# A gated linear attention stage in two sub-chunks of 64 tokens a tile

## The edit

A tile of 128 tokens is handled as two sub-chunks of 64 tokens. There are 6 levels instead of 7, and each level runs over all heads at once. A level's scores are, per group, two products of 64 columns, one for each sub-chunk, which write the partitions 0 to 63 and 64 to 127 of one bank. VectorE raises the queries of all heads (before, half of them were raised on GpSimd); GpSimd raises all the keys in one instruction. The diagonal comes from 4 products of 512 columns of q*k with a block of ones, and `att` has half the columns. A state in the middle of the tile (`state_mid`) is formed before each `attend`, for which the transposes of k and the products of the first two batches' states are moved ahead in the tile. In the last tile the transposes of x1 come after the attends. Removed lines that the kernel above shows are left out in longer runs.

```diff
-LEVELS = 7
+SUB = 64
+NSUB = C // SUB
+LEVELS = 6
...
+        bank_lev = [bank_x] + [bank_s[l % 2] for l in range(LEVELS - 1)]
...
-        att = a_("att", [P, G, 2, C])
-        state = a_("state", [P, G, 2, HV])
+        att = a_("att", [P, G, 2, SUB])
+        state = a_("state", [P, NSUB, G, HV])
...
-            def level(t, l, first=False):
+            def level(t, l):
                 s = 1 << l
...
+                pe.wait_ge(q_ready, t * NQ + HP + l)
+                if l == 0:
+                    pe.wait_ge(g_out, t * NG + 7)
+                else:
+                    pe.wait_ge(k_ready, t * LEVELS + l)
+                    if l < 3:
+                        pe.wait_ge(diag_out, t + 1)
                     else:
...
+                        pe.wait_ge(lev_out, t * LEVELS + l - 1)
                 for g in range(G):
-                    last = nc.tensor.matmul(ps[:, bank_x, 2 * g:2 * g + 2], qk[:, g, :], select,
-                                            start=True, stop=True)
+                    for c in range(NSUB):
+                        right = q2[:, g, :, sub(c)].rearrange("p h (n s) -> p h n s", s=2 * s)[:, :, :, s:2 * s]
+                        last = nc.tensor.matmul(ps[sub(c), bank_lev[l], g * SUB:(g + 1) * SUB], k[:, g, sub(c)],
+                                                right, start=True, stop=True)
+                last.then_inc(lev_done, 1)
+            def diag(t, first):
+                wait_alone(pe, qk_ready, t + 1)
+                if not first:
+                    wait_alone(pe, st_out, t * B)
+                for c in range(NSUB):
+                    for par in range(2):
+                        last = nc.tensor.matmul(ps[sub(c), bank_s[par], :], ones[head(par), :],
+                                                qk[head(par), :, sub(c)], start=True, stop=True)
                 last.then_inc(diag_done, 1)
...
             def transpose_k(t):
                 for hp in range(HP):
-                    pe.wait_ge(lev_out, t * NL + NL - HP + hp + 1)
-                    pe.wait_ge(k_ready, t * NL + NL - HP + hp + 1)
+                    pe.wait_ge(lev_out, t * LEVELS + LEVELS - 1 + hp)
+                    pe.wait_ge(k_ready, t * LEVELS + LEVELS)
                     for b in range(B):
                         g = hp * B + b
-                        last = nc.tensor.transpose(ps[:, bank_s[hp], b * P:(b + 1) * P], k[:, g, :], ident)
+                        last = nc.tensor.transpose(ps[:, bank_s[1 - hp], b * P:(b + 1) * P], k[:, g, :], ident)
                     last.then_inc(kt_done, 1)
             def attend(t, b, first):
                 if b == 0:
...
+                    pe.wait_ge(q_ready, t * NQ + NQ)
+                    pe.wait_ge(lev_out, t * LEVELS + LEVELS)
+                    if not first:
                         pe.wait_ge(y_out, t * B)
-                        pe.wait_ge(st_out, t * B)
                 if b >= 2:
                     pe.wait_ge(o_out, t * B + b - 1)
...
+                pe.wait_ge(st_mid, t * B + b + 1)
+                for h in range(H):
+                    g, par = (h // 2) * B + b, h % 2
+                    for c in range(NSUB):
+                        nc.tensor.matmul(ps[sub(c), bank_o[b % 2], h * HV:(h + 1) * HV], q2[:, g, par, sub(c)],
+                                         state[:, c, g, :], start=h == 0, stop=False, skip_group_check=True)
+                for h in range(H):
+                    g, par = (h // 2) * B + b, h % 2
+                    for c in range(NSUB):
+                        last = nc.tensor.matmul(ps[sub(c), bank_o[b % 2], h * HV:(h + 1) * HV],
+                                                att[sub(c), g, par, :], v[sub(c), b, h * HV:(h + 1) * HV],
+                                                start=False, stop=True, skip_group_check=True)
                 last.then_inc(o_done, 1)
-            def new_state(t, b):
...
+            def new_state(t, half):
+                if half == 0:
+                    wait_alone(pe, kt_out, t * HP + HP)
+                    wait_alone(pe, g_out, g_vg(t, 3) + 1)
+                else:
+                    wait_alone(pe, st_out, t * B + 2)
+                for b in range(*HALVES[half]):
+                    for hp in range(HP):
+                        g = hp * B + b
+                        for par in range(2):
+                            h = 2 * hp + par
+                            for c in range(NSUB):
+                                last = nc.tensor.matmul(
+                                    ps[head(par), bank_s[c], (b % 2) * 2 * HV + hp * HV:(b % 2) * 2 * HV + (hp + 1) * HV],
+                                    kt[sub(c), g, head(par)], v[sub(c), b, h * HV:(h + 1) * HV], start=True, stop=True)
                 last.then_inc(st_done, 1)
...
-                level(t, 6)
+                transpose_k(t)
                 token_group(t, 6)
+                new_state(t, 0)
                 token_group(t, 7)
...
                 nxt = lambda j: feature_group(g_next(t, j), j, t + 1)
                 attend(t, 0, first)
+                if last:
+                    attend(t, 1, first)
+                    new_state(t, 1)
+                    attend(t, 2, first)
+                    attend(t, 3, first)
+                    transpose_x1(lambda b, c: x1[:, b * D + c * P:b * D + (c + 1) * P])
+                    return
                 pe.wait_ge(x_split, t + 2)
                 nxt(0)
-                new_state(t, 0)
                 attend(t, 1, first)
                 nxt(1)
                 nxt(2)
                 new_state(t, 1)
                 attend(t, 2, first)
                 nxt(3)
-                new_state(t, 2)
                 attend(t, 3, first)
                 nxt(4)
-                new_state(t, 3)
                 nxt(5)
                 nxt(6)
...
-                for b in range(1, 4):
-                    gate_out(t, b)
+                gate_out(t, 1)
+                for hp in range(HP):
+                    act.wait_ge(kt_done, t * HP + hp + 1)
+                    nc.scalar.activation(kt[:, half(hp), :].rearrange("p b c -> p (b c)"),
+                                         ps[:, bank_s[1 - hp], :], ACT.Copy).then_inc(kt_out, 1)
+                gate_out(t, 2)
+                gate_out(t, 3)
                 if not first:
                     act.wait_ge(ln_in, t)
                     nc.scalar.activation(sdev, vare, ACT.Sqrt).then_inc(ln_root, 1)
                 if last:
-                    x1_hi(0)
                     for b in range(B):
                         square(t, b)
+                    x1_hi(0)
                     return
...
             def raise_q(t, l):
                 s = 1 << l
                 n = C // (2 * s)
-                dve.wait_ge(q_ready[0], t * NQ + l + 1)
+                dve.wait_ge(q_ready, t * NQ + HP + l)
                 if l:
                     dve.wait_ge(tot_ready, t * LEVELS + l)
                 for par in range(2):
...
+                    rows = head(par)
+                    left = total(l)[rows].rearrange("p g (n two) -> p g n two", two=2)[:, :, :, 0:1]
+                    right = q2[rows, :, par, :].rearrange("p g (n s) -> p g n s", s=2 * s)[:, :, :, s:2 * s]
+                    op = nc.vector.tensor_tensor(right, right, left.to_broadcast([HK, G, n, s]), ALU.mult)
+                op.then_inc(q_ready, 1)
+            def scores_out(t, l):
                 s = 1 << l
...
+                n = SUB // (2 * s)
+                dst = att[:].rearrange("p g h (n s) -> p (g h) n s", s=2 * s)[:, :, :, s:2 * s]
+                src = ps[:, bank_lev[l], :].rearrange("p (g n s) -> p g n s", n=n, s=s)
+                msk = masks[:, l, :].bitcast(I32).rearrange("p (o n s) -> p o n s", o=1, s=s)
+                if l == 0:
+                    wait_alone(dve, diag_out, t + 1)
+                else:
+                    wait_alone(dve, lev_out, t * LEVELS + l)
+                nc.vector.copy_predicated(dst, msk.to_broadcast([P, 2 * G, n, s]), src).then_inc(lev_out, 1)
+            def level(t, l):
+                dve.wait_ge(lev_done, t * LEVELS + l + 1)
+                raise_q(t, l)
+                if l == 0:
+                    diagonal(t)
+                scores_out(t, l)
             def diagonal(t):
-                dve.wait_ge(lev_out, t * NL + HP)
                 wait_alone(dve, diag_done, t + 1)
...
+                src = ps[:, bank_s[0]:bank_s[1] + 1, :].rearrange("p h (g c) -> p h g c", c=SUB)
+                msk = eye.bitcast(I32).rearrange("p (o q c) -> p o q c", o=1, q=1)
+                nc.vector.copy_predicated(att[:].rearrange("p g h c -> p h g c"),
+                                          msk.to_broadcast([P, 2, G, SUB]), src).then_inc(diag_out, 1)
             def inverse_roots(t):
                 dve.wait_ge(rms_root, t + 1)
...
-            def state_out(t, b):
...
+            def state_mid(t, b):
+                dve.wait_ge(st_done, t * 2 + b // 2 + 1)
                 if b == 0:
```

(126 more changed lines are left out.)

33 lines of the change are left out of this document (7 added, 26 removed).

## The program it belongs to

```python
q = (x @ Wq) * 64 ** -0.5; k = x @ Wk; v = x @ Wv        # 4 heads, 64 wide; v 128 wide
g = log_sigmoid(x @ gk_w1 @ gk_w2 + gk_b) / 16
def step(S, inp):                                         # one token; S is [64, 128] per head and batch
    qt, kt, vt, gt = inp
    S = jnp.exp(gt)[:, None] * S + kt[:, None] * vt[None, :]
    return (S, qt @ S)
o = o * rsqrt(mean(o * o, -1) + EPS) * rms_w              # per head
x = layernorm(x + (o * silu(x @ Wg)) @ Wo)
h = silu(lin(x, w1)) * lin(x, w2)                         # 256 -> 1024
h = gelu(lin(h, h1)); h = gelu(lin(h, h2))                # 1024 -> 1024, exact gelu
x = layernorm(x + lin(h, w3))                             # 1024 -> 256
```

## Where the time went without the edit

| | before |
|---|---|
| median of 3 runs | 1173.99 us (1171.64 to 1174.23) |
| profiled execution, its own time | 1172.27 us |
| its span in the profile | 1170.5 us |
| TensorE matmuls, busy | 1107.5 us (95%) |
| VectorE, busy | 735.6 us (63%) |
| ScalarE, busy | 449.9 us (38%) |
| GpSimd, busy | 223.4 us (19%) |
| TensorE share of the chain that ended last | 70% |
| VectorE share of that chain | 17% |

### Profiler output for the unedited kernel

The page is one execution under the profiler, slowest core; times in us unless marked ns, Lnnn a source line. Parts: engine busy times, 40 slices in busy tenths (PEclk is TensorE's granted clock), DMA queues, the critical chain, the costliest instruction groups (busy, mean ns, idle before and its releaser), DMA issues.

```text
span 1170.5 us, 17370 instructions
## 1 busy us (share of the span) xinstructions
PE 1107.5 (95%) x5984; PEld 952.6 (81%) x5984; DVE 735.6 (63%) x1326; ACT 449.9 (38%) x726; POOL 223.4 (19%) x304
## 2 busy tenths in 40 slices
PE   7889899998989898889999999999999999999997
PEld 4778787888878787778888888888888888888886
DVE  7778888888888888774363373453553643734634
ACT  3163636364545445343142251151341431512411
POOL 3725262525253534400000000000000000000000
PEclk8899989898989898999999999999999999999999
DMA  7175202020101011250000000000000000000000
GB/s 248 41 270 182 86 0 85 0 85 0 55 30 55 30 43 29 95 234 1 1 1 19 1 18 0 0 18 0 0 18 0 0 18 0 8 10 0 19 1 20
DMA packets 16943, 50.23 MB, mean 43 GB/s; under 512 B 1744, under 2 KB 10384, under 8 KB 16144
## 3 DMA queue, kind: packets, MB, share of 16 engines
q1 hardware_dynamic: 16912, 49.81, 12.3%
HBM read 45.62 MB, written 15.73 MB: 52 GB/s over the span
## 4 chain that ended last, share of the span: by engine, by line
PE 70%; DVE 17%; issue 6%; ACT 5%; SPq 1%; DMA 1%; DVEq 0%; POOL 0%; ACTq 0%; POOLq 0%
PE ps L603 49%; PE ps L388 8%; PE ps L440 5%; PE ps L681 5%; DVE att L958 4%; DVE state L1047 2%; DVE q L922 2%; DVE q L937 2%; DVE att L965 1%; DVE small L1033 1%; ACT rounded L779 1%; ACT gl L705 1%; PE ps L500 1%; PE ps L501 1%; DVE rounded L1071 1%
## 5 line engine op out<-in xcount | busy, mean ns | idle before, releaser
L862 ACT ACTIVATE hf<-ps,scales 128x512 f32<-128x512 f32 x128 | 88.0, 688 | 342.6 <-PE ps L603 342.5
L603 PE MATMUL ps<-ha_hi,wh1r 128*128 128x512 f32 x512 | 200.1, 391 | 0.0
L603 PE MATMUL ps<-ha_lo,wh1r 128*128 128x512 f32 x512 | 199.4, 389 | 0.0
L603 PE MATMUL ps<-hb_lo,wh2r 128*128 128x512 f32 x512 | 199.2, 389 | 0.0
L603 PE MATMUL ps<-hb_hi,wh2r 128*128 128x512 f32 x512 | 199.2, 389 | 0.0
L440 PE MATMUL ps<-q,k 128*128 128x128 f32 x896 | 125.3, 294 | 31.8 <-DVE q L922 18.9
L440 PEld LDWEIGHTS ps<-q,k 128*128 128x128 f32 x896 | 119.3, 207 | 43.6 <-DVE q L922 20.4
L1180 DVE CAST ha_hi<-hf 128x512 fp32r<-128x512 f32 x64 | 27.4, 428 | 158.2 <-ACT hf L862 158.2
L603 PEld LDWEIGHTS ps<-ha_hi,wh1r 128*128 128x128 f32 x512 | 96.1, 188 | 22.6 <-issue 2.0
L603 PEld LDWEIGHTS ps<-hb_lo,wh2r 128*128 128x128 f32 x512 | 96.1, 188 | 20.0
L603 PEld LDWEIGHTS ps<-hb_hi,wh2r 128*128 128x128 f32 x512 | 96.1, 188 | 19.9
(11 more groups left out here) (141 smaller groups left out, 2125.5 us busy)
## 6 DMA issues: line engine op xcount, KB each, us to landing
stage<-dw SPq DMA_DIRECT2D x32, 352.0 KB, 3.0
dw<-in_wh SPq DMA_DIRECT2D x2, 4096.0 KB, 27.9
xs<-in_xT SPq DMA_DIRECT2D x8, 512.0 KB, 3.8
xtok<-in_x SPq DMA_DIRECT2D x8, 512.0 KB, 3.6
wh1r<-dw SPq DMA_DIRECT2D x1, 4096.0 KB, 12.4
wh2r<-dw SPq DMA_DIRECT2D x1, 4096.0 KB, 12.1
out<-x SPq DMA_DIRECT2D x7, 512.0 KB, 2.9
dw<-in_w SPq DMA_DIRECT2D x1, 3072.0 KB, 15.8
```

The costliest lines, as they stand in the source:

```text
L603: last = nc.tensor.matmul(dst, as_is(w[:, c, m * P:(m + 1) * P]), as_is(half[:, c, :]), start=c == 0 and half is h_hi, stop=c == n - 1 and ...
L862: nc.scalar.activation(hf[:, m % 2, :], ps[:, m % 4, :], ACT.Gelu, scale=scales[:, layer + 1, m:m + 1]).then_inc(gelu_done, 1)
```

## Measured

Slower: a run takes 2.6% more time than it did.

| | before | after |
|---|---|---|
| median | 1174.11 us (1171.64 to 1174.23, 4 runs) | 1203.16 us (1202.42 to 1206.54, 4 runs) |
| span of the profiled execution | 1170.5 us | 1200.9 us |
| TensorE matmuls, busy | 1107.5 us | 1073.3 us |
| VectorE, busy | 735.6 us | 705.5 us |
| GpSimd, busy | 223.4 us | 132.2 us |

The ratio is 1.0259, 95% interval 1.0244 to 1.0274. All three engines of the recurrence have less to do, and the kernel takes 29 us longer.

What follows compares the result with a forecast made beforehand. TensorE and VectorE were taken to share the attention tile's limit, so only shortening both counts. Net 3 us a tile saved 18 over six tiles, first and last tiles cancelling at 4: 1174 - 18 = 1156 us, range 1130 to 1192.

Steps and rivals of the forecast that it cites:

- +2.5 us a tile: First attend waits for the middle state behind VectorE work; TensorE idles about 4 us; net cost 2.5 us a tile.
- the transposes that moved away: Transposes leaving the stretch before the first attend, subtracted from the new wait to give +2.5 us a tile.
- My reading of the clock: TensorE, after a 2.67 us idle: eight matmuls in 2.08 us, where sixteen took 1.95, read as the lower clock.
- The levels on TensorE: A level falls from 1.95 to 1.2 us if column halves overlap, saving 6 us a tile with the dropped level.
- My way to a slower kernel: Column halves don't overlap: each attend costs 1.95 us more, tiles grow 5 us, ending about 1208 us; slower overall 0.26.
- The levels' stretch: Attention stretch in which the levels run: shrinks from 37.5 to about 32 us, as both engines lose work.
- The raise: VectorE takes over GpSimd's half of raising the queries: 12 pieces of 64x512, about 11 us a tile, estimated.
- The last tile: Middle states and the transposes of x1 now stand in line there, giving back 4 us.
- The first tile: Start of the attention stage: gives about 4 us more gain, beyond the 18 us over six tiles.
- The feed-forward stage, taken as untouched: The feed-forward half, over half of the span, is untouched by the change.

## Afterwards

### Why the prediction was wrong

I had forecast 1156 us and a gain of 18; measured were 1203.16 us and a loss of 29, outside the range of 1130 to 1192.

**The main cause.** The middle state stands in VectorE's in-order list behind the split of the next x, which can only start when the last token group has ended, and behind the normalizing of the tile before. The first attend of a tile waits for it, so that TensorE stood idle for 4.47 us a tile, and behind that the attend ran at a granted clock of 0.53, mostly at 1.2 GHz. With the middle states moved ahead of these pieces in VectorE's list, and nothing else changed, the kernel took 1161.07 us, 1.0% less than the kernel before; a tile took 58.66 us instead of 64.58. And a wait of the same kind put into the kernel before, alone, made it 1201.59 us. The order of these instructions cost 42 us (1203.16 - 1161.07), more than the loss of 29: without the wait the change gains, though only 12 us (1161.07 beside 1172.6 us for the kernel before).

**The wait was seen, and its price was mis-sized.** I counted an idle of about 4 us (measured 4.47) and entered it as +2.5 us a tile, net of the transposes that moved away. The stretch from the last token group to the next level 0 grew by 5.4 us, from 25.04 to 30.47, although transposes and half of the state products had left it; moving the middle states took 5.9 us a tile off. Three things were missing. The transposes that moved away, credited with 4 - 2.5 = 1.5 us, had taken 0.93 (242.02 to 242.95 us in the kernel before). The lower clock after an idle was named, but no term of the sum stood for it: after the 4.47 us the attend took 3.7 us where it took 2.04 at 2.4 GHz, and in the kernel before, with the wait added, an idle of 3.11 us cost 4.9 us a tile. And a second new wait was not seen: the second half of the state products waits 2.05 us for the state renewed by VectorE, the third attend 0.71 us for its middle state, and from the state products on TensorE ran at 1.2 GHz for 6.8 us. Over six tiles this term was short by about 3 us each, 18 us of the error.

My reading of the clock rested on one row, eight level products in 2.08 us behind an idle of 2.67 us. That wait stands in seven of the eight tiles of the kernel before, and in the six other ones the eight products behind it ran at 2.4 GHz, in 1.17 or 1.18 us; the clock fell about 2 us after their start. So the kernel before already paid for some 6.8 us at 1.2 GHz a tile, and the change traded this for 10.3 us.

**The levels on TensorE were sized well.** I had put a level at 1.2 us if the column halves overlap. A level took 1.08 us in place of 1.70, which saves 5.4 us a tile with the dropped level (7 x 1.70 - 6 x 1.08), beside the 6 that I entered. My way to a slower kernel, that they don't overlap, gave 1208 us, and the measured time came near it by chance: an attend took 2.04 us instead of 1.71, not twice as long. The Trainium skill ("TensorE: Matmul & The Clock Gate", Part 3, on packing small matmuls) states that products at different column positions of the array run concurrently; the traces here agree, with 34 ns for a product of half the columns where a full one took 106 ns.

**The levels' stretch did not follow, and this error is as large.** I expected it to fall from 37.5 to about 32 us since both engines lose work in it. It fell by 1.9 us instead of 5.5, to 34.2, which is 3.6 us a tile or about 20 us over six tiles. The 37.5 came from a tile with much time at the lower clock; a neighbour had 36.1. TensorE's matmul time in it fell by 6.1 us, of which some 3.3 were the clock, VectorE's by 3.0, and the stretch by 1.9: the rest turned into idle time of TensorE, 5.8 us a tile, behind the split of the gated output (2.1 us), a score copy (1.6), the product q*k on GpSimd (1.0) and a raise (0.95). I had treated two busy times as a bound, though each level is a chain of keys, raise, products and copy through three engines. The raise also cost 12.4 us a tile (86.5 us in seven tiles), not 11, since its pieces start beside GpSimd's piece for the keys and end only 1.24 us or more behind it; with half of the keys left out the untouched raise fell from 1011 to 830 ns a piece and the kernel to 1187.45 us, with half of the raise left out it took 1184.65 us. The Trainium skill ("SBUF — State Buffer", Who interferes with whom) says that VectorE and GpSimd contend for one shared pair of ports. It also says, in its Summary: rules for kernel authors, that of two such pieces the one that comes second is blocked whole. The trace agrees: GpSimd comes first in these levels, its piece for the keys takes 1.07 us beside the raise and 1.06 us without it, and the raise, 1.38 us alone, takes 2.11 us.

**Ends of the kernel.** The last tile cost 4.8 us more (forecast: 4 us). The first tile, which I had credited with 4 us, cost 1.9 us more: it has waits of the same kind, 2.65 us before its first attend among them, and with the middle states moved it ended 3.9 us before the old kernel's (79.69 beside 83.59 us), as credited. The feed-forward stage, taken as untouched, took 4.3 us more: its first layer's products took 395 ns instead of 391, its last layer's 281 and 284 instead of 276 and 279. Moving its tensors by 504 bytes in the kernel before changed nothing (1172.45 us beside 1172.6 us), so that cause stays open.

### What to carry to other kernels

When a change puts a new result between two engines, look first at what already stands ahead of it in the producing engine's in-order list, and at what that work waits for: here four instructions in the wrong place cost 42 us, more than twice what the whole rewrite had been forecast to gain. A row at the lower clock is no clean base either: look at the same row in the neighbouring tiles. Price an idle of TensorE with the stretch at the lower clock that follows it and with everything chained behind it, not with the idle alone. Lower busy times on two engines that hand work back and forth are no forecast for the stretch: the chain through them is, and pieces that run on VectorE and GpSimd at the same time should be priced one behind the other where the trace shows them so.

### What was not expected of the hardware

An idle of TensorE of 3.11 us cost 4.9 us a tile. Leaving out half of GpSimd's elements made VectorE's unedited pieces 18% shorter (1011 to 830 ns), and in levels 2 to 4 VectorE's raise ended 1.23 to 1.26 us after GpSimd's piece in either case. And the 391 ns products of the first feed-forward layer took 395 ns in a program that differs in the stage before and in the size of a block of constants.
